# Two layer norms, a recurrent block, a gate and the routing moved from stages of their own into slots of the experts' loop

**Profile.** One profiled execution on the slowest core, in us unless ns is written; L12 is line 12 of the kernel. 1 busy time (PEld: TensorE's weight loads), 2 busy tenths in 40 slices (PEclk: granted clock), 3 DMA queues, 4 the chain that ended last, 5 costly groups with the idle time before them and its releaser, 6 DMA issues. The chain is left out here.

```text
span 3166.9 us, 62620 instructions
## 1 busy us (share of the span) xinstructions
PE 2971.2 (94%) x19816; PEld 2281.9 (72%) x19816; DVE 2200.7 (69%) x7381; ACT 2016.4 (64%) x6255; POOL 1716.5 (54%) x2842
## 2 busy tenths in 40 slices
PE   6899999999999999999999999999988578799999
PEld 4677777777777777777777777777764224699998
DVE  4677777788887788888877887888765565433333
ACT  3666666777777777777777777777755332344444
POOL 5777777766666676666666666666662230000000
PEclk9999999999999999999999999999999799899999
DMA  2000000000000000000000000000000000000000
GB/s 56 8 8 8 8 8 8 2 1 21 2 1 1 1 1 1 21 2 2 1 1 1 1 1 1 2 1 1 1 3 2 0 0 27 4 11 10 10 10 10
DMA packets 23116, 20.78 MB, mean 7 GB/s; under 512 B 3768, under 2 KB 19760, under 8 KB 22832
## 3 DMA queue, kind: packets, MB, share of 16 engines
q1 hardware_dynamic: 20784, 13.10, 1.4%
q0 software_dynamic: 2048, 4.20, 0.9%
HBM read 13.09 MB, written 4.19 MB: 5 GB/s over the span
## 5 line engine op out<-in xcount | busy, mean ns | idle before, releaser
L439 POOL TENSOR_SCALAR lay_probs<-lay_probs,lay_inverse 128x256 f32<-128x256 f32 (+1 forms) x2048 | 887.0, 452 | 658.7 <-DVE lay_inverse L704 642.8
L890 ACT ACTIVATE lay_probs<-lay_probs,lay_least 128x256 f32<-128x256 f32 (+1 forms) x2048 | 903.3, 442 | 445.3 <-DVE lay_least L695 445.3
L695 DVE CUSTOM_DVE_ANT_0 lay_probs<-lay_ps_unit,lay_mask 128x256 f32<-128x256 f32 (+1 forms) x2048 | 589.6, 353 | 62.9 <-PE lay_ps_unit L502 62.4
L709 DVE COPY lay_probsT<-lay_ps_unit 128x512 f32<-128x512 f32 x512 | 351.2, 686 | 180.1 <-PE lay_ps_unit L527 178.6
L502 PEld LDWEIGHTS lay_ps_unit<-lay_K,lay_Q 64*128 64x128 f32 x4096 | 333.6, 187 | 124.9 <-issue 92.1
L502 PE MATMUL lay_ps_unit<-lay_K,lay_Q 64*128 64x256 f32 (+1 forms) x4096 | 406.8, 338 | 8.2 <-DVE lay_probsT L709 8.2
L890 ACT ACTIVATION_READ_ACCUMULATOR lay_probs<-lay_probs,lay_least 128x1 f32 x2048 | 382.6, 187 | 0.0
L429 POOL TENSOR_TENSOR lay_hidden_lo<-lay_hidden,lay_hidden_hi 128x512 fp32r<-128x512 f32 x256 | 323.6, 1283 | 17.7 <-ACT lay_hidden_hi L883 17.7
L1898 DVE SCALAR_TENSOR_TENSOR exp_total<-exp_ps_y,exp_route_now,exp_total 128x128 f32<-128x128 f32 x512 | 144.2, 344 | 271.9 <-PE exp_ps_y L1814 271.9
L1861 ACT ACTIVATE exp_hidden<-exp_ps_hidden,exp_b_col 128x512 f32<-128x512 f32 x256 | 175.9, 687 | 244.0 <-PE exp_ps_hidden L1804 244.0
L405 POOL TENSOR_TENSOR lay_O_lo<-lay_O,lay_O_hi 128x512 fp32r<-128x512 f32 x256 | 329.2, 1286 | 0.7 <-ACT lay_O_hi L912 0.7
(11 more groups left out here) (289 smaller groups left out, 6538.0 us busy)
## 6 DMA issues: line engine op xcount, KB each, us to landing
out<-exp_total SPq DMA_DIRECT2D x16, 256.0 KB, 2.3
first_raw<-in_L_tok_W SPq DMA_DIRECT2D x8, 256.0 KB, 5.1
first_raw_q<-in_L_tok_Wq SPq DMA_DIRECT2D x4, 256.0 KB, 2.6
first_raw_k<-in_L_tok_Wk SPq DMA_DIRECT2D x4, 256.0 KB, 2.9
first_raw_v<-in_L_tok_Wv SPq DMA_DIRECT2D x4, 256.0 KB, 3.8
first_raw_o<-in_L_tok_Wo SPq DMA_DIRECT2D x4, 256.0 KB, 4.6
all_expert_w<-in_L_ffn_w SPq DMA_DIRECT2D x1, 1024.0 KB, 5.3
all_expert_w<-in_L_ffn_w SPq DMA_DIRECT2D x8, 128.0 KB, 4.7
```

Source lines behind the costliest of these rows:

```text
L439: gp.tensor_scalar(probs[k % 2][:, a:b], probs[k % 2][:, a:b], inverse[k % 2][:, q:q + 1], 1.0, ALU.mult, ALU.mult)\
L695: dve.tensor_tensor_reduce(out=probs[k % 2][:, a:b], in0=unit_ps[k % 2][h][:, own:own + width], in1=mask[:, 2 * P - width:2 * P], scale=SC ...
L709: dve.tensor_copy(probsT[k % 2][:, 0:4 * P], unit_ps[k % 2][0][:, :]).then_inc(turned_out[0], 1)
L890: act.activation(own, own, ACT.Exp, bias=least[k % 2][:, q:q + 1], scale=-1.0, accum_out=sums[k % 2][:, q:q + 1]).then_inc(exped, 1)
```

**Timings so far.**

| | us |
|---|---|
| median of 3 runs | 3168.95 |
| profiled execution, its own time | 3168.74 |
| its span in the profile | 3166.9 |
| TensorE (PE) busy in the span | 2971.2 (94%) |
| VectorE (DVE) | 2200.7 (69%) |
| ScalarE (ACT) | 2016.4 (64%) |
| GpSimd (POOL) | 1716.5 (54%) |

**Task.**

```python
    h = _L0_tok_ref(x, ...)                                  # embedding and 4 layers
    h = h + _L0_attn_ref(_layernorm(h, axis=-1), ...)
    h = h + _L0_ffn_ref(_layernorm(h, axis=-1), ...)

def _L0_attn_ref(x, ...):
        r = x
        h = _layernorm(x, ln_w, ln_b)
        xg, v = jnp.split(h @ W_in.T, 2, axis=-1)
        v = conv1d(v, conv_w, 5 taps) + conv_b
        Lam = exp(-exp(nu_log)) * (cos(exp(theta_log)) + 1j * sin(exp(theta_log)))
        Be = v @ (B * exp(gamma_log)).T
        states = scan(state = Lam * state + Be, along the sequence)
        out = gelu(xg) * (states @ C.T).real
        return out @ W_out.T + b_out + r

def _L0_ffn_ref(x, ...):
        logits = x @ gate_w + gate_b                         # 8 experts
        weights = softmax over the 2 largest, 0 elsewhere
        h = relu(x @ w1[e] + b1[e]);  expert_out = h @ w2[e] + b2[e]
        return sum over e of expert_out[e] * weights[e]
```

**Change tried.** The four stages between the layers and the experts, and the experts, become one stage, `fused_stage`, written out without loops. It has 145 slots. Slot `s` runs unit `s - 16` of the experts and, behind it, step `s - 8p` of every pair `p` for which that lies between 0 and 16: so a pair's norms, recurrent part, gate and routing take 17 slots, in which the experts of the pairs ahead run. Up to three pairs are in such steps at once. VectorE's part of a slot is, in this order: `ahead` (x2 and x1 in step 2, drive_c in 5, X2 in 13, x_lo in 14, the second choice in 15), the unit's four additions, `behind` (v_pad in 3, drive, scan and state_c in 5, the product in 7, h in 8, logits and first choice in 14, the shares in 15). The hidden sums have one set of two banks instead of two sets; the other banks go to the steps.

A variance is now made by a 128 x 128 matrix of 1/128, which puts it on all partitions at once; ScalarE turns it into the inverse root by Ln and Exp(-0.5 x) over 128 x 512 elements; the diagonals, their matmuls, the reciprocals and Sqrt are gone. The gate gives its logits by tile directly, without transposes. The first residual is read from `hT` itself, not from a copy. The cosine, sine and decay tables are made by VectorE and ScalarE behind the last 10 of 64 pairs of the layers, and the recurrent weights are loaded during the embedding.

```diff
@@ layers_stage
+        TABLES = TOTAL - 10
+                    if g >= TABLES:
+                        tables.tables_on_vector(dve, (g - TABLES) * JS + j - 1)
+                    if g == TABLES and j == 0:
+                        tables.exponents_on_scalar(act)
+                    if g == TABLES and j == 3:
+                        tables.sines_on_scalar(act)
-def norm_stage(...)
-def recurrent_stage(...)
-def routing_stage(...)
-def experts_stage(...)
+def fused_stage(nc, hT, ident, weights, experts, eps, out):
+    LEAD = 2 * E
+    UNITS = PAIRS * E
+    SLOTS = LEAD + UNITS + 1
+        def steps(s):
+            return [(p, s - p * E) for p in range(PAIRS) if 0 <= s - p * E <= LEAD]
+        @block.tensor
+            def first(u, f):
...
+                if u >= 1:
+                    pe.wait_ge(hidden_out, u * 2 + (f - 1))
+                bank = hidden_ps[f][:, :]
...
+            def step(p, k):
+                if k == 0:
+                    pe.matmul(centre_ps[:, :], centre[:, :], h, start=True, stop=True).then_inc(centred1, 1)
+                if k == 1:
+                    pe.wait_ge(squares1, p + 1)
+                    pe.matmul(even_ps[:, :], mean[:, :], squared1[:, :], start=True, stop=True).then_inc(variances1, 1)
+                if k == 3:
+                    pe.matmul(odd_ps[:, :], w_inT[:, :], X[:, :], start=True, stop=True).then_inc(projected, 1)
+                if k == 4:
+                    for t in range(3):
+                        last = pe.matmul(even_ps[:, :], taps[t][:, :], v_pad[:, :, 2 * t:2 * t + SEQ],
+                if k == 7:
+                    pe.matmul(even_ps[0:N, :], C_cos[:, :], state_c[:, :], start=True, stop=False)
+                    pe.matmul(even_ps[0:N, :], C_sin[:, :], state_s[:, :], start=False, stop=True).then_inc(y_made, 1)
+                if k == 8:
+                    pe.matmul(odd_ps[:, :], w_outT[:, :], product[:, :], start=True, stop=True).then_inc(o_made, 1)
+                if k == 11:
+                    pe.matmul(centre_ps[:, :], centre[:, :], h, start=True, stop=True).then_inc(centred2, 1)
+                if k == 12:
+                    pe.matmul(odd_ps[:, :], mean[:, :], squared2[:, :], start=True, stop=True).then_inc(variances2, 1)
+                if k == 14:
+                    for t in range(T):
+                        last = pe.matmul(odd_ps[:, t * E:(t + 1) * E], X2[:, t * P:(t + 1) * P], weights.gate[:, :],
+                if k == 16:
+                    pe.wait_ge(routed, p + 1)
+                    pe.transpose(start_ps[:, 0:P], route_now[p % 2][:, :], ident[:, :]).then_inc(route_turned, 1)
...
+            step(0, 0)
+            fold()
+            pe.wait_ge(prepared, 2)
+            for s in range(1, SLOTS):
+                u = s - LEAD
+                if has_unit(u):
+                    first(u, 0)
+                if has_unit(u - 1):
+                    second(u - 1, [0, 1])
+                if has_unit(u):
+                    first(u, 1)
+                if has_unit(u - 1):
+                    if (u - 1) % E == 0:
+                        start((u - 1) // E)
+                    second(u - 1, [2, 3])
+                for p, k in steps(s):
+                    step(p, k)
+        @block.scalar
+            def step(p, k):
+                if k == 0:
+                    act.activation(squared1[:, :], centre_ps[:, :], ACT.Square).then_inc(squares1, 1)
+                if k == 1:
+                    act.wait_ge(variances1, p + 1)
+                    for n in (1, 0):
+                        act.activation(log1[n][:, :], even_ps[:, :], ACT.Ln, bias=eps_of[n][:, :],
+                                       scale=1.0 + n * eps).then_inc(logs1, 1)
+                    for m, n in enumerate((1, 0)):
+                        act.activation(inverse1[n][:, :], log1[n][:, :], ACT.Exp, scale=-0.5).then_inc(inverses1, 1)
+                if k == 2:
+                    act.activation(X[:, :], x2[:, :], ACT.Identity, ...)
+                if k == 3:
+                    act.activation(gated[:, :], odd_ps[0:N, :], ACT.Gelu).then_inc(gelued, 1)
+                if k == 4:
+                    # Bv and the two halves of Bv_turned from even_ps, ACT.Identity
+                if k == 11:
+                    act.activation(squared2[:, :], centre_ps[:, :], ACT.Square).then_inc(squares2, 1)
+                if k == 12:
+                    act.activation(log2[:, :], odd_ps[:, :], ACT.Ln, bias=eps_of[0][:, :]).then_inc(logs2, 1)
+                    act.activation(inverse2[:, :], log2[:, :], ACT.Exp, scale=-0.5).then_inc(inverses2, 1)
+                if k == 13:
+                    act.activation(x_hi[p % 2][:, :], X2[:, :], ACT.Copy).then_inc(x_hi_made, 1)
+                if k == 15:
+                    act.activation(ratio[:, :], gap[:, :], ACT.Exp).then_inc(ratios, 1)
+                if k == 16:
+                    act.activation(routeT[p % 2][:, :], start_ps[:, 0:P], ACT.Copy).then_inc(routeT_made, 1)
+            for s in range(SLOTS):
+                u = s - LEAD
                if has_unit(u):
                    for f in range(FS):
                        act.activation(hidden[e % 2][f][:, :], hidden_ps[f][:, :], ACT.Relu,
...
                for p, k in steps(s):
                    step(p, k)
+        @block.vector
+            for s in range(SLOTS):
+                for p, k in steps(s):
+                    ahead(p, k)
+                if has_unit(s - LEAD - 1):
+                    add_expert(s - LEAD - 1)
+                for p, k in steps(s):
+                    behind(p, k)
```

More of the change, by code:

```diff
@@ L973, in _ @@
                 take_piece(("f", f), f, drain_base, 1, g)
[L978 to L998, removed]
@@ L1244, in __init__ @@
         self.nu, self.theta, self.gamma = (pool.sbuf(name, [P, 1]) for name in ("nu", "theta", "gamma"))
-        self.loaded = pool.sem("loaded")
-        self.loads = 17
+        self.norm_w = pool.sbuf("norm_w", [P, 1])
+        self.norm_b = pool.sbuf("norm_b", [P, 1])
+        self.gate = pool.sbuf("gate", [P, E])
+        self.gate_row = pool.sbuf("gate_row", [P, E])
+        self.tiny = [pool.sbuf(f"tiny{t}", [P, 1]) for t in range(8)]
+        self.turns_i = pool.sbuf("turns_i", [P, 1], I32)
+        self.cos = pool.sbuf("cos", [P, 2, SEQ])
+        self.sin = pool.sbuf("sin", [P, 2, SEQ])
+        self.part = [pool.sbuf(f"part{t}", [P, SEQ]) for t in range(2)]
+        self.decay = pool.sbuf("decay", [P, 2, SEQ])
+        self.loaded = pool.sem("loaded")
+        self.gate_row_zeroed = pool.sem("gate_row_zeroed")
+        self.exped = pool.sem("exped")
+        self.angles = pool.sem("angles")
+        self.sined = pool.sem("sined")
+        self.chain = pool.sem("chain")
+        self.loads = 21
+        self.chained = 0
     def load(self, sp):
@@ new lines, in sines_on_scalar, with tables_on_vector, chained @@
+    def sines_on_scalar(self, act):
+        act.wait_ge(self.angles, 1)
+        act.activation(self.tiny[1][:, :], self.theta[:, :], ACT.Sin, scale=0.5).then_inc(self.sined, 1)
+        act.activation(self.tiny[2][:, :], self.theta[:, :], ACT.Sin, scale=0.25).then_inc(self.sined, 1)
+    def tables_on_vector(self, dve, step):
+        tiny, theta, cos, sin, decay, part = self.tiny, self.theta, self.cos, self.sin, self.decay, self.part
+        TWO_PI_HI = 6.28125
+        TWO_PI_LO = 0.0019353071795864769
+        half_sin, quarter_sin, half_cos, c_step, s_step, spare = (tiny[t] for t in (1, 2, 3, 4, 5, 6))
+        doublings = SEQ.bit_length() - 1
+        def chained(instruction):
+            self.chained += 1
+            instruction.then_inc(self.chain, 1)
+            dve.wait_ge(self.chain, self.chained)
+        if step == 0:
+            dve.wait_ge(self.exped, 4)
+            chained(dve.tensor_scalar(self.B[:, :], self.B[:, :], self.gamma[:, 0:1], None, ALU.mult))
@@ L1491, in _ @@
             chained(dve.memset(sin[:, 0, 0:1], 0.0))
[L1492 to L1493 removed]
+        if 5 <= step < 5 + 2 * doublings:
+            width = 1 << (step - 5) // 2
+            if step % 2:
                 c0, s0 = cos[:, 0, 0:width], sin[:, 0, 0:width]
@@ L1521, in _ @@
-            dve.wait_ge(folded, 6)
-            for k in range(TAPS):
-                bank, at = (o_ps[0], k * P) if k < 4 else (o_ps[1], 0)
-                low = k % 2 * N
-                dve.tensor_copy(taps[k // 2][low:low + N, :], bank[0:N, at:at + P])
-            dve.tensor_copy(bias_B[:, :], B_ps[1][:, 0:1])
-            for low in (0, N):
-                dve.tensor_copy(bias_im[low:low + N, :], B_ps[1][N:P, 0:1])
-                last = dve.tensor_scalar(bias_re[low:low + N, :], B_ps[1][0:N, 0:1], -1.0, None, ALU.mult)
@@ L1676, in load @@
             sp.dma_start(self.w2[:, e, :, :], w2[e].rearrange("(f p) d -> p f d", p=P)).then_inc(self.loaded, DMA)
-def experts_stage(nc, hT, X, routes, ident, weights, out):
-    w1, b1, w2, b2 = weights.dram
+def fused_stage(nc, hT, ident, weights, experts, eps, out):
```

(294 more changed lines are left out.)

842 lines of the change are left out of this document (250 added, 592 removed).

**Estimate beforehand.** TensorE was taken as the bound throughout; 2368.6 us of layers + 75 lead + 439.6 experts + 160 steps + 30 stalls + 2 for the store's end gave 3075 us, range 3030 to 3125 us.

**After the run.** Run time went down by 2.5%.

The changed kernel takes 3088.39 us (median of 4 runs, 3086.19 to 3094.34) against 3169.32 us for the kernel before on the same chip: a ratio of 0.9747, with a 95% interval of 0.973 to 0.9764. It is faster by some 80 us.

What follows compares the result with a forecast made beforehand.

Steps and rivals of the forecast that it cites:

- bound by chains between engines: Four stages ahead of the experts, 356 us before: bound by chains between engines, their setups and barriers; the change removes them.
- TensorE as the bound of the slots: Slots with experts: TensorE is the bound, a pair's steps add 11.0 us, 160 us for about 14.5 pairs.
- The lead: Ahead of the first expert unit: setup, folded weights and pair 0's chain of some 30 dependent operations, estimated 75 us.
- Waits for ScalarE: In the slots: Relu stands behind two Ln, two Exp and a table load; 2 us a pair, 30 us in all.
- its case for a slow end: Fused stage: five loads a pair ending on TensorE (103 us), 64 us more waits, 150 us before the first unit: 3285 us.
- The layers' end: Layers ahead of the fused stage: taken to end at 2368.6 us, as in the kernel before.
- VectorE and GpSimd have room: Changed kernel: these two engines have room; no time was added for them.
- The sum: Whole kernel: 2368.6 + 75 + 439.6 + 160 + 30 + 2 for the store's end = 3075 us.

**Why the prediction was right, and where its sum was off.**

**The main cause.** The kernel gained 79 us of span because the work between the layers and the experts, 355.9 us in four stages of its own, now runs under the experts' matmuls. There it costs 176.8 us of lengthened experts, 69.0 us of lead, and 30.9 us in the layers: 276.7 us in place of 355.9. Without the overlap there is no gain: with the same steps run ahead of the experts instead of beside them the kernel took 3373 us, the steps alone 525.4 us, 170 us longer than the four stages of before.

By the rows below, smaller work of TensorE is a large part of it too, and no run shows that share by itself. The prediction had the four stages bound by chains between engines, yet TensorE was busy there for 251.8 of the 355.9 us, at a granted clock of 0.87. The change takes out of this the matmuls that made the variances and spread the inverse roots, and puts two matmuls with the 128 x 128 mean matrix in their place. The first four lines are of before (2368.6 to 2724.6 us), the last two of the slots:

```profile
L1109 PE MATMUL nr_ps_spread<-nr_diag,nr_ones 128*128 128x512 f32 x64 | 35.7, 686 | 14.3 <-DVE nr_diag L1175 14.3
L1109 PE MATMUL ne_ps_spread<-ne_diag,ne_ones 128*128 128x512 f32 x32 | 17.3, 625 | 1.5 <-DVE ne_diag L1175 1.5
L1116 PE MATMUL nr_ps_v<-nr_mean,nr_squared 128*128 128x1 f32 x128 | 16.7, 252 | 0.0
L1116 PE MATMUL ne_ps_v<-ne_mean,ne_squared 128*128 128x1 f32 x128 | 16.1, 247 | 0.0
...
L1442 PE MATMUL fus_ps_odd<-fus_squared,fus_mean 128*128 128x512 f32 x30 | 15.4, 594 | 0.0
L1403 PE MATMUL fus_ps_even<-fus_squared,fus_mean 128*128 128x512 f32 x28 | 14.3, 594 | 0.0
```

These are 85.8 us for 16 pairs, in part at a lower clock, against 29.7 us for 14.5 pairs. Had the old matmuls gone under the experts as they were, some 50 us of the 79 would by these rows be lost (85.8 x 14.5 / 16 - 29.7 = 48); this is an estimate, and was not tried.

**TensorE as the bound of the slots: right.** A slot is one unit of the experts with the steps behind it. The prediction took eleven 512-column matmuls and the gate, 11.0 us a pair, for the price of a pair's steps and put 160 us for 14.5 pairs. Measured are 176.8 us, of which 17.5 us are waits for ScalarE, so 159 us are work. With three more such matmuls a pair the slots grew by 39.2 us, 0.87 us for each.

**The lead: right in size.** Forecast were 75 us, measured 69.0 us from the layers' end to the first expert matmul.

**Waits for ScalarE: right cause, too large.** Forecast were 30 us, for a Relu that stands behind two Ln, two Exp and a table load, and the same again in the second norm. The trace has five loads of 1.28 us a pair, one at each switch between Ln, Exp and Gelu. The prediction had them as its case for a slow end, in which all 6.4 us a pair end on TensorE and the time is 3285 us; but only one wait a pair reaches TensorE, 1.2 us behind the first norm and none behind the second. With functions that need no switch the slots fell by 23.9 us and TensorE had no wait left. The Trainium skill, page "ScalarE: Activation LUTs", section "Table sets: the hidden batching unit", says that Ln followed by Exp needs one load, because one set holds both. This trace does not agree: 13 loads stand at the Ln of the first norm and 13 at its Exp in 500 us.

**The layers' end: the step that failed.** The sum began with the layers ending at 2368.6 us, as before, though the change puts 76 VectorE operations of the tables behind the last ten pairs: it put their cost at nothing, and gave no reason. Its "VectorE and GpSimd have room" held in the slots, where TensorE waits for neither, and not in the layers. The layers ended 30.9 us later. With the tables made at the start of the fused stage they ended at 2373.1 us, 26.4 us earlier, and the whole kernel was 9.6 us of span shorter, at a lead longer by 16.8 us. So moving the tables into the layers was a loss. There a table operation stands in VectorE's order ahead of the next scores, and GpSimd's normalized probabilities, which TensorE waits for, come later. From 2000 us to the end of the layers these waits went from 0.9 us in the kernel before (first line) to 16.3 us (second line).

```profile
PE lay_ps_unit L519 <- POOL lay_probs L439: 0.9, 1, 0.9
PE lay_ps_unit L523 <- POOL lay_probs L443: 16.3, 16, 1.7
```

Of the 16.3 us, 13.9 us fall between 2026 and 2244 us, where the first and the last table operation of VectorE stand. The same move put two table loads and six small functions on ScalarE, but these are over at 2049 us, and 13.0 us of the waits come after that. The rest of the 26.4 us, some 10 us, stands in the trace as longer busy time of TensorE for the same work (376.6 us against 366.4 us with the tables outside), which no run explains.

The remaining 4.5 us of the layers' delay did not go with the tables. Nearly 3 us of them are there early: an addition to the hidden state that starts at 171.14 us in the kernel before starts at 174.01 us with the tables outside the layers. The early loads of the recurrent weights may be the cause; that was not tried.

**The sum.** The prediction added 2368.6 us of layers, 75 of lead, 439.6 of experts, 160 of steps, 30 of waits and 2 for the last store to 3075 us; measured are 2399.5 + 69.0 + 619.1 = 3087.6 us. The layers' 31 us were missing, and lead and waits were 6 and 12 us too large. These errors cancel in part, so the sum came nearer than its terms.

**What to carry to other kernels.**

Beside a stage bound by TensorE, the steps of a chain cost here about their TensorE time (159 us) plus a lead (69 us) and some waits (17.5 us); price such a move by that, count the TensorE work that the steps need, and check the order of each engine whose results free TensorE's banks. A mean busy share under 80% does not show room: VectorE was 77% busy in the first 2000 us, and 28 us more of its work delayed the layers by 26 us. Before small operations are put into a stage, look at which engine's order they stand in and whether that order is on the path. Table switches were mostly hidden here: of 6.4 us a pair, taking them all out won back 1.6 us (23.9 us for 15 pairs).

**What was not expected of the hardware.**

Small VectorE operations with two inputs from on-chip memory became up to six times as long beside GpSimd. In the layers of the changed kernel:

```profile
2035.60 2.49 POOL L433 TENSOR_TENSOR lay_hidden_lo<-lay_hidden,lay_hidden_hi 128x512 fp32r<-128x512 f32 x2
2036.29 0.14 DVE L1082 TENSOR_SCALAR recw_tiny<-recw_tiny 128x1 f32<-128x1 f32 x1
2036.47 0.41 DVE L1083 TENSOR_TENSOR recw_theta<-recw_theta,recw_tiny 128x1 f32<-128x1 f32 x1
2036.92 0.15 DVE L1084 TENSOR_SCALAR recw_tiny<-recw_tiny 128x1 f32<-128x1 f32 x1
2037.11 1.00 DVE L1085 TENSOR_TENSOR recw_theta<-recw_theta,recw_tiny 128x1 f32<-128x1 f32 x1
```

The subtraction of 128 x 1 columns that begins at 2037.11 us ends at 2038.11 us, as GpSimd's pair of operations does at 2038.09 us, and the one before it ends at 2036.88 us, where half of that pair is done (2035.60 + 2.49 / 2 = 2036.85 us); the one-input operations beside them keep their 0.15 us. With the tables outside the layers, while GpSimd was idle, a product of two such columns took 159 ns on the mean, in them 677 ns. The Trainium skill, page "SBUF — State Buffer", section "Who interferes with whom", has one pair of ports that VectorE and GpSimd share, and whoever starts first holds it for the whole instruction; a VectorE instruction with two inputs from this memory contends for it with a GpSimd instruction that reads there. This trace agrees, with the 1.00 us of an operation that took 0.16 us outside the layers. Not only two-input operations grew: the copies of 128 x 256 values took 0.75 and 1.25 us in the layers and 0.29 us outside them.

Second, TensorE's granted clock averaged 0.69 in 400 us of steps without experts, in which TensorE was 55% busy, and 1.00 in the slots at 97%. In those steps the same output matmul took 1.10 us in one place (2501.78 us) and 2.05 us in another (2534.37 us), so the chain ran in part at half clock.
